# Block-diagonal queries beside block-diagonal keys, spread by DMA, in a transformer layer's attention stage

**Profiler page.** The page is one execution under the profiler, slowest core; times in us unless marked ns, Lnnn a source line. Parts: engine busy times, 40 slices in busy tenths (PEclk is TensorE's granted clock), DMA queues, the critical chain, the costliest instruction groups (busy, mean ns, idle before and its releaser), DMA issues.

```text
span 941.3 us, 23514 instructions
## 1 busy us (share of the span) xinstructions
PE 793.2 (84%) x6290; PEld 590.8 (63%) x6290; DVE 783.5 (83%) x2516; ACT 589.6 (63%) x1349; POOL 551.1 (59%) x1345
## 2 busy tenths in 40 slices
PE   1799999889999989999999898999999789996470
PEld 0466766666666666666666666666667367765470
DVE  7778899899989888898999898989886688884681
ACT  1477777777777777777777677777776324341351
POOL 5266666666666566666666666666567137776424
PEclk9999999999999999999999999999999799999595
DMA  9000000000000000000000000000000281111210
GB/s 262 10 1 1 2 1 1 0 0 0 0 0 0 0 0 0 0 0 0 0 0 0 0 0 0 0 0 0 0 1 2 58 257 45 34 45 30 55 52 21
DMA packets 27521, 20.71 MB, mean 22 GB/s; under 512 B 4384, under 2 KB 22560, under 8 KB 27488
## 3 DMA queue, kind: packets, MB, share of 16 engines
q1 hardware_dynamic: 24368, 18.97, 7.0%
q0 software_dynamic: 3120, 1.35, 0.7%
HBM read 11.24 MB, written 9.08 MB: 22 GB/s over the span
## 4 chain that ended last, share of the span: by engine, by line
PE 42%; DVE 18%; issue 16%; ACT 13%; POOL 8%; DMA 1%; DVEq 0%; POOLq 0%; ACTq 0%
PE ps_o L1164 6%; PE ps_a L1140 6%; ACT k_diag L943 6%; PE ps_a L1141 5%; PE ps_w L1105 5%; POOL slot_tok L866 5%; PE ps_w L1098 5%; ACT probs L959 4%; DVE xn L512 4%; PE ps_s L1151 4%; PE ps_s L1152 3%; DVE neg_max L435 3%; PE ps_o L1169 3%; DVE at L512 2%; PE ps_b L1181 2%
## 5 line engine op out<-in xcount | busy, mean ns | idle before, releaser
L818 POOL TENSOR_SCALAR_AFFINE_SELECT probs<-probs 128x256 f32<-128x256 f32 x512 | 213.2, 416 | 258.2 <-ACT probs L959 255.0
L435 DVE TENSOR_REDUCE neg_max<-ps_a 128x2 f32<-128x512 f32 (+1 forms) x384 | 260.7, 686 | 50.1 <-PE ps_a L1141 44.0
L959 ACT ACTIVATE probs<-ps_s 128x384 f32<-128x384 f32 x512 | 245.1, 494 | 69.9 <-PE ps_s L1152 63.9
L1141 PE MATMUL ps_a<-k_diag,qT_max 128*128 128x512 f32 x384 | 224.9, 586 | 0.0
L1151 PE MATMUL ps_s<-qT,k_diag 128*128 128x256 f32 x512 | 181.4, 354 | 6.3 <-ACT probs L959 6.2
L1140 PE MATMUL ps_a<-mask_sb,eye_b 128*128 128x512 bf16 x384 | 150.3, 391 | 8.8 <-ACT qT_max L951 5.2
L821 POOL TENSOR_SCALAR_AFFINE_SELECT probs<-probs 128x128 f32<-128x128 f32 x512 | 149.2, 291 | 0.0
L1152 PE MATMUL ps_s<-qT,k_diag 128*128 128x256 f32 x512 | 143.3, 280 | 0.0
L1151 PEld LDWEIGHTS ps_s<-qT,k_diag 128*128 128x128 f32 x512 | 97.4, 190 | 36.2 <-ACT probs L959 20.6
L1105 PE MATMUL ps_w<-eye_r,aug 128*128 128x128 f32 x768 | 93.0, 252 | 19.7 <-ACT k_diag L943 8.1
L1152 PEld LDWEIGHTS ps_s<-qT,k_diag 128*128 128x128 f32 x512 | 97.3, 190 | 17.3
(11 more groups left out here) (156 smaller groups left out, 1480.3 us busy)
## 6 DMA issues: line engine op xcount, KB each, us to landing
x_dram<-x_sb SPq DMA_DIRECT2D x1, 4096.0 KB, 16.8
out_x<-fin SPq DMA_DIRECT2D x16, 256.0 KB
w_sb<-in_w SPq DMA_DIRECT2D x8, 256.0 KB, 4.2
slot_tok<-lot_tok,lot_slot POOLq DMA_INDIRECT x64
mask_f<-in_masks SPq DMA_DIRECT2D x1, 512.0 KB, 3.7
ow_sb<-in_ow SPq DMA_DIRECT2D x2, 256.0 KB, 4.4
b_sb<-in_b SPq DMA_DIRECT2D x1, 512.0 KB, 4.2
x_sb<-in_x SPq DMA_DIRECT2D x1, 384.0 KB, 3.3
```

The source lines that it names most:

```text
L435: v.tensor_reduce(o, i, AX.X, ALU.max, negate=True).then_inc(max_done, 1)
L818: gp.affine_select(out=d, in_=d, compare_op=ALU.is_ge, fill=zero, base=0, pattern=[[0, 2], [1, P]], channel_multiplier=-1)
L959: s.activation(probs[j % NPB][:], ps_s[j % 2][:, P:4 * P], ACT.Exp, scale=SM_SCALE).then_inc(exp_done, 1)
L1141: mm(bank, q, keys, start=False, stop=True).then_inc(sa_done, 1)
```

**Timings so far.**

| what | value |
|---|---|
| median of 3 runs | 944.02 us (943.74 to 945.45) |
| profiled execution | 942.99 us, its span 941.3 us |
| granted TensorE clock, mean | 0.966 |
| loads of 256 KB (w_sb and the other weights), from issue to landing | 4.2 us, median of 8 |
| busy, share of the span | PE 84%, VectorE 83%, ScalarE 63%, GpSimd 59% |

**Reference program.**

```python
def attn(query, Wq, Wk, Wv, Wo, bo):          # query = layernorm(x), 32 x 256 x 128
    q, k, v = (query @ Wq.T), (query @ Wk.T), (query @ Wv.T)   # 16 heads of 8
    q, k = rotary(q), rotary(k)
    scores = einsum('bhqd,bhkd->bhqk', q, k) * 8 ** -0.5
    mask = (j > i) | (j < i - 127)            # own and the 127 earlier positions
    a = softmax(where(mask, -inf, scores))
    return einsum('bhqk,bhkd->bhqd', a, v) @ Wo.T + bo
x = x + layernorm(attn(layernorm(x)))
xf = layernorm(x)                              # 8192 tokens
eid = argmax(softmax(xf @ router_w + router_b))
rank = running count of the token within its expert; valid = rank < 160
y_tok = relu(xf @ w1[eid] + b1[eid]) @ w2[eid] + b2[eid]
yov = relu(xf @ ow1 + ob1) @ ow2 + ob2
x = x + layernorm(where(valid, y_tok, yov))
```

**Patch.** Keys are copied out of PSUM once per half, compact (kT, ring of 3), by ScalarE; four DMA transfers a half, one for each slot of 32 partitions, spread them into a single k_diag. Shifted queries are copied to a single qT and spread in the same way, by four transfers a half, into a single q_diag. The final scores now have compact keys as weights and block-diagonal queries as moving data: 12 units of 512 columns a batch in place of 32 matmuls of 256. Probabilities lie in two buffers of four heads each; the exponential takes 512 columns at a time (12 a batch, in place of 16 of 384), and the mask takes four heads at once (4 x 2 operations a batch in place of 16 x 2). The rings of aug, v_aug and kT are of 3, the front of the pipeline starts a batch's work one step earlier, the router's part ends one step later, and the orders in all five programs are rewritten. x's large load is issued by ScalarE's queue.

```diff
@@ -46,7 +46,8 @@
 HC = HID // P
 N = B * T
 SLOTS = NE * CAP
-NPB = 8
+NU = 12
+RING = 3
 QUAD = 4
 LNS = 3 * TT
 HALF = CAP // 2
@@ -145,7 +146,6 @@
         bo_sb = sb("bo_sb", [P, D])
         cos_sb = sb("cos_sb", [P, TT, DH])
         sin_sb = sb("sin_sb", [P, TT, DH])
-        mask_f = sb("mask_f", [P, 2, 4 * P])
         mask_sb = sb("mask_sb", [P, 2, 4 * P], BF16)
         eye_f = sb("eye_f", [P, P])
...
@@ -165,7 +165,9 @@
         tok_id = sb("tok_id", [P, NT], I32)
 
 
-        k_diag = [sb(f"k_diag{i}", [P, G, HG, T], F32R, held=phase1) for i in range(2)]
+        k_diag = sb("k_diag", [P, G, HG, T], F32R, held=phase1)
+        q_diag = sb("q_diag", [P, G, HG, T], F32R, held=phase1)
+        kT = [sb(f"kT{i}", [P, G, T], F32R, held=phase1) for i in range(RING)]
         xn = sb("xn", [P, TT, D], held=phase1)
         ln_st = sb("ln_st", [P, LNS, 6], held=phase1)
         ln_mv = sb("ln_mv", [P, LNS, 2], held=phase1)
@@ -178,13 +180,14 @@
         rope_s = sb("rope_s", [P, TT, 2 * NH, DH], held=phase1)
         rope = sb("rope", [P, TT, 2 * NH, DH], held=phase1)
         v_raw = sb("v_raw", [P, TT, NH, DH], held=phase1)
-        aug = [sb(f"aug{i}", [P, TT, 2 * NH, SLOT], F32R, held=phase1) for i in range(2)]
+        aug = [sb(f"aug{i}", [P, TT, 2 * NH, SLOT], F32R, held=phase1) for i in range(RING)]
         ones_f = sb("ones_f", [P, 2 * TT * NH], held=phase1)
         qT_max = sb("qT_max", [P, G, T], F32R, held=phase1)
-        qT = [sb(f"qT{i}", [P, G, T], F32R, held=phase1) for i in range(2)]
+        qT = sb("qT", [P, G, T], F32R, held=phase1)
         neg_max = sb("neg_max", [P, TT, NH], held=phase1)
-        v_aug = [sb(f"v_aug{i}", [P, TT, NH, SLOT], held=phase1) for i in range(2)]
-        probs = [sb(f"probs{i}", [P, 3 * P], held=phase1) for i in range(NPB)]
+        v_aug = [sb(f"v_aug{i}", [P, TT, NH, SLOT], held=phase1) for i in range(RING)]
+        probs = [sb(f"probs{i}", [P, HG, 3, P], held=phase1) for i in range(2)]
+        mask_f = probs[1][:].rearrange("p h a n -> p (h a n)")[:, 0:8 * P].rearrange("p (a n) -> p a n", a=2)
         oT = sb("oT", [P, G, T], held=phase1)
         rden = sb("rden", [P, NH], held=phase1)
...
@@ sync @@
+            def spread_k(b, i, half):
+
+                sp.wait_ge(kT_ready, 2 * b + half + 1)
+                settle(sp, sp_passed)
+                wait(sp, sa_done, NU * (b - 1) + NU // 2 * (half + 1))
+                for c in range(HG):
+                    q = slice(32 * c, 32 * c + 32)
+                    sp.dma_start(k_diag[q, 2 * half:2 * half + 2, c, :].bitcast(F32),
+                                 kT[i][q, 2 * half:2 * half + 2].bitcast(F32)).then_inc(k_spread[half], 16)
+
+            def spread_q(b, half):
+
+                sp.wait_ge(qT_ready, 2 * b + half + 1)
+                settle(sp, sp_passed)
+                wait(sp, s_done, NU * (b - 1) + NU // 2 * (half + 1))
+                for c in range(HG):
+                    q = slice(32 * c, 32 * c + 32)
+                    sp.dma_start(q_diag[q, 2 * half:2 * half + 2, c, :].bitcast(F32),
+                                 qT[q, 2 * half:2 * half + 2].bitcast(F32)).then_inc(q_spread[half], 16)
+
+            def step(n, par, has):
+                if has(n):
+                    spread_q(n, 1)
+                if has(n + 2):
+                    spread_k(n + 2, (par + 2) % RING, 0)
+                if has(n + 1):
+                    spread_q(n + 1, 0)
+                if has(n + 2):
+                    spread_k(n + 2, (par + 2) % RING, 1)
+
+            sp.wait_ge(diag_clear, 2)
+            steady(sp, step)
...
@@ vector @@
-            def spread_k(b, par, half, cs):
-
-                dve.wait_ge(kt_done, 2 * b + half + 1)
-                for c in cs:
-                    q = slice(32 * c, 32 * c + 32)
-                    last = v.tensor_copy(k_diag[par][q, 2 * half:2 * half + 2, c, :],
-                                         ps_w[q, half].rearrange("p (g t) -> p g t", t=T))
-                last.then_inc(kdiag_dve, 1)
...
+                nx = (par + 1) % RING
 
                 def between(k):
 
-                    if f2 and k == 1:
-                        row_max(n + 1, 0)
-                    if f2 and k == 2:
-                        spread_k(n + 1, 1 - par, 1, (3,))
-                    if f2 and k == 3:
-                        row_max(n + 1, 1)
-                    if f2 and k == 4:
-                        row_max(n + 1, 2)
-                    if b2 and k == 5:
+                    if has(n + 1) and k == 0:
+                        row_max(n + 1, 3)
+                    if has(n - 4) and k == 1:
+                        logits_out(n - 4)
+                    if has(n + 1) and k == 1:
+                        row_max(n + 1, 4)
+                    if has(n + 1) and k == 2:
+                        row_max(n + 1, 5)
+                        shift(n + 1, nx, 0)
+                    if has(n - 1) and k == 4:
                         divide(n - 1, 0)
-                    if f2 and k == 8:
-                        row_max(n + 1, 3)
-                    if f2 and k == 9:
-                        row_max(n + 1, 4)
-                    if b2 and k == 10:
+                    if has(n + 1) and k == 5:
+                        row_max(n + 1, 6)
+                    if has(n + 1) and k == 7:
+                        row_max(n + 1, 7)
+                    if has(n - 1) and k == 8:
                         divide(n - 1, 1)
-                    if f2 and k == 11:
-                        row_max(n + 1, 5)
-                    if f1 and k == 12:
-                        rotary(n + 2)
-                    if f2 and k == 13:
-                        row_max(n + 1, 6)
-                    if f2 and k == 14:
-                        row_max(n + 1, 7)
-                        shift(n + 1, 1 - par, 0)
+                    if has(n + 1) and k == 10:
                         row_max(n + 1, 8)
-                    if f2 and k == 15:
+                    if has(n + 1) and k == RSQRT_STEPS + 2:
                         row_max(n + 1, 9)
-
+                    if has(n + 1) and k == RSQRT_STEPS + 4:
+                        row_max(n + 1, 10)
+                    if k == RSQRT_STEPS + 5:
+                        if has(n - 1):
+                            attn_out(n - 1)
+                        if has(n + 1):
+                            row_max(n + 1, 11)
+                        if has(n + 3):
+                            rotary(n + 3)
+                        if has(n + 1):
+                            shift(n + 1, nx, 1)
+                        if has(n + 2):
+                            row_max(n + 2, 0)
+
+                if has(n + 1):
+                    row_max(n + 1, 2)
                 norms(n, has, between)
-                if has(n + 3) and not has(n + 2):
+                if has(n + 4) and not has(n + 3):
                     constants()
-                if b2:
-                    attn_out(n - 1)
-                if f2:
-                    row_max(n + 1, 10)
-                    row_max(n + 1, 11)
-                if f1:
-                    spread_k(n + 2, par, 0, (2, 3))
-                if f2:
-                    shift(n + 1, 1 - par, 1)
-                if b4:
-                    logits_out(n - 3)
+                if has(n + 2):
+                    row_max(n + 2, 1)
...
@@ gpsimd @@
-            def causal(b, j):
-
-
-                J = NH * b + j
-                pool.wait_ge(exp_done, J + 1)
+            def causal(b, g):
+
+
+                pool.wait_ge(exp_done, NU * b + 3 * g + 3)
                 settle(pool, pool_passed)
-                pr = probs[j % NPB]
-                d = pr[:, 0:2 * P].rearrange("p (a q) -> p a q", a=2)
+                pr = probs[g % 2]
+                d = pr[:, :, 0:2, :]
                 gp.affine_select(out=d, in_=d, compare_op=ALU.is_ge, fill=zero, base=0,
-                                 pattern=[[0, 2], [1, P]], channel_multiplier=-1)
-                e = pr[:, 2 * P:3 * P]
+                                 pattern=[[0, HG], [0, 2], [1, P]], channel_multiplier=-1)
+                e = pr[:, :, 2, :]
                 gp.affine_select(out=e, in_=e, compare_op=ALU.is_ge, fill=zero, base=-1,
-                                 pattern=[[-1, P]], channel_multiplier=1).then_inc(sel_done, 1)
+                                 pattern=[[0, HG], [-1, P]], channel_multiplier=1).then_inc(sel_done, 1)
...
@@ scalar @@
-            def spread_k(b, par, half, c, last_c):
+            def evict_k(b, i, half):
 
                 act.wait_ge(kt_done, 2 * b + half + 1)
-                q = slice(32 * c, 32 * c + 32)
-                last = s.copy(k_diag[par][q, 2 * half:2 * half + 2, c, :],
-                              ps_w[q, half].rearrange("p (g t) -> p g t", t=T))
-                if c == last_c:
-                    last.then_inc(kdiag_act, 1)
-
-            def evict_q(b, half, dst, shifted, ready):
-
```

(267 more changed lines are left out.)

162 lines of the change are left out of this document (49 added, 113 removed).

**Predicted.** TensorE and VectorE, both nearly full in the attention stage, were taken as the bound. A batch falling 2.4 us to 19.4 saves 77 us over 32 batches, less about 5 for the ends: 944 - 72 = 872 us, range 838 to 915.

**Effect.** The kernel now needs 8.2% more time.

The changed kernel takes 1022.08 us (median of 4 runs, 1020.83 to 1025.16) beside 944.74 us before; the ratio is 1.0822, with a 95% interval of 1.0792 to 1.0851. The profiled execution took 1020.83 us, its span 1019.1 us. The forecast was 872 us.

A forecast was written before the change was run, and what follows sets the result against it.

The forecast's parts named there:

- The reading of engine loads: Attention stage: TensorE and VectorE each busy 19.6 us of a 21.8 us batch; after the change about 18.6 and 17.5.
- the allowance: Attention stage: VectorE's wait for GpSimd may grow with masks of about 1.2 us; 0.5 us a batch allowed.
- a deeper lead takes most of the small waits away: Attention stage: most small waits go, so a batch was expected at about 19.4 us, 2.4 us less.
- The rival named in the forecast: Attention stage: four DMA waits of about 1 us, VectorE held longer; batch 22.3 us, kernel about 960; chance of slower 0.09.
- The part on the masks: Attention stage, strongest opposing case: VectorE held longer by masks, beside four DMA waits; no separate size given.
- The ends: Start and end of the pipeline: one more partial step at each, about 5 us off the 77 us saved.

**Why the forecast of 872 us was wrong.**

**The cause of the measured outcome** is the new order of work on VectorE. It puts the second normalisation of a batch (xn2) near the end of VectorE's step, behind the attention output, the rotary products, the shift of the maxima and a row maximum, while TensorE closes its step with the transposes of xn2. TensorE stands still for 1.96 us in every batch, and from about the end of that wait the granted clock is 0.50, for about 3 us behind seven of the eight waits between 320 and 520 us and for about 10 us behind the other. With nothing but xn2 moved ahead of that last block, the kernel took 932.1 us where the changed kernel takes 1022.1: 90.0 us, more than the 77 us by which it is slower than before (944.7).

**Where the time goes, by batch.** 22.0 us before, 24.5 after. With the wait filled with 16 matmuls that nothing reads the clock stays at 1.00 and a batch takes 23.2 us (kernel 990.7 us); with the wait removed it takes 21.0. So the low clock costs about 1.2 us a batch and the standstill about 2.2.

**The reading of engine loads was about right, and did not decide.** The forecast took a batch of the kernel before as 21.8 us, from a count of row maxima; from transpose to transpose it is 22.0. It had TensorE's busy time fall by 1.1 us a batch. With xn2 moved it fell from 180.3 / 200 x 22.0 = 19.8 to 180.3 / 200 x 21.0 = 18.9 us. VectorE was forecast at 17.5 us plus 0.5 us for being held by GpSimd, and showed 177.2 / 200 x 21.0 = 18.6 us; with the mask head by head 17.5 us. The holding was real and twice the allowance. In the changed kernel a residual add of 128x256 took 1071 ns with long masks and 416 ns with short ones, and masks issued head by head brought the changed kernel from 1022.1 to 1010.3 us; with xn2 moved they brought nothing (933.7 beside 932.1 us). The Trainium skill, on the page "SBUF — State Buffer", section "Who interferes with whom", says that a VectorE instruction with two SBUF inputs contends with a GpSimd instruction that reads SBUF. The trace agrees: the 16-element subtraction of the shift took 1.28 us beside GpSimd's rotary sum of 1.27 us, both ending near 401.7 us, and 0.19 us in the other half of the step.

**The step that failed: "a deeper lead takes most of the small waits away".** It was taken from the ring sizes, not from the order of the five programs. Two things in it were wrong. First, the reordering made a new and larger wait, which could have been read from the two new programs side by side: what TensorE's last item of a step needs was placed almost last on VectorE. Second, even with that wait gone the small ones did not shrink. TensorE is idle 19.7 of 200 us with xn2 moved, and was idle 19.7 before. Before, the largest was a wait of 1.40 us, for the attention output, at the very same transposes; with xn2 moved there are four, of 0.8, 0.5, 0.5 and 0.4 us at the longest, three of them for ScalarE's copies out of PSUM. The forecast batch of 19.4 us left 19.4 - 18.6 = 0.8 us for TensorE's waits, and 19.7 / 200 x 21.0 = 2.1 us were there. This and 0.3 us more of busy time make the 21.0 us, and (21.0 - 19.4) x 32 = 51 us is most of the 60 us by which even the kernel with xn2 moved lies above 872 us. Why these four waits stay was read from the trace and not tried.

**The rival named in the forecast had the right side and the wrong cause.** It said that waits for DMA, four a batch, beside a VectorE held longer by masks, would make a batch of 22.3 us. The spreads landed in 2.0 us, the trace has a single wait of 0.2 us for one of all 512, and with all of them in place the kernel with xn2 moved beats the kernel before. The part on the masks held, at 11.8 of the 77 us, and only while VectorE made TensorE wait.

**The clock was not in the forecast at all.** The kernel before stands still 1.40 us at the same place and keeps 1.00; the changed one stands still 1.96 us, is busy 171 of 200 us where it was 180, and does not. The 16 extra matmuls show that the standstill is needed for the fall: put into it, they bring the clock back. Its length alone does not tell when the clock falls: with masks head by head every wait was 1.54 us, and behind some of them the clock fell and behind others, in the same run, it did not. The Trainium skill says on the page "TensorE: Matmul & The Clock Gate", section "What's actually happening", that the lower clock is the default and that activity releases the engine from it; by that rule filler work of no use keeps the clock up, and the trace agrees: 1.00 in place of 0.91, and 31.4 us less.

**The ends were under-counted.** One more partial step at each end was put at 5 us. From the start to the first residual add it is 99.3 us before and 105.1 us with xn2 moved, from the last one to the end of the span 194.4 and 202.4 us: 14 us together. The trace shows one part at the start: with x loaded over a second queue the mask table lands 10.9 us after its issue instead of 3.7. That this delay sets the start was not tried alone.

**What to carry to other kernels.**

When a change rewrites the order of several engines' programs, put the orders side by side before adding up loads: for the last item of each engine's step, ask where in the producer's step its input is made. A standstill of TensorE is dearer than its length where the clock falls after it. And when a large saving turns into a loss, look for the one wait that recurs in every step, and move its producer into idle time, before giving up the change.

**What the runs showed of the hardware that was not expected.**

- A standstill of TensorE of 1.96 us in a batch of 24.5 us, with shorter ones of 0.8 and 0.5 us elsewhere in it, was followed by a granted clock of 0.50 for about 3 us behind seven of eight waits and about 10 us behind the other; one of 1.40 us in a batch of 22.0 us was not. One of 1.54 us in a batch of 23.9 us, with masks head by head, went both ways in one run: 0.50 behind the wait that ended at 420.45 us, 1.00 behind those that ended at 397.72 and 493.25 us.
- The time at the lower clock varied from batch to batch in the same run: 23.9 and 26.7 us for two successive batches with equal work.
- 16 matmuls a batch, of 256 bf16 columns each (1.92 us together), without any use, took 31.4 us off the kernel.
- One mask of 128x1024 took 1098 ns, one of 128x256 405 ns: four of the small ones cost GpSimd more than the long one (1.62 us), yet VectorE's add beside them took 416 ns in place of 1071.
